# Layer 1 of a two-layer spectral network: turning the image tiles on VectorE in 32x32 blocks, and a float32 skip product on eight tiles of the TensorE array

## The chip, the cores and the metric

The program runs on the eight cores of one Trainium2 chip, one image of the batch on each, with no exchange between cores. Its time is the device time of the slowest core in microseconds (us), as the median of several runs. The names in this text: TensorE is PE (its weight loads are PEld), VectorE is DVE, ScalarE is ACT, GpSimd is POOL, and SyncE (SP) issues the transfers.

## What is computed

Each of two layers normalizes its input by groups of two channels, and adds to it a spectral convolution plus a skip product over the 64 channels. An image is 256 x 256 points with 64 channels in float32. Layer 1, the one that is changed, is in short:

```python
def _L1_conv_ref(x, conv, skip_kernel, skip_bias):
    x_ft = jnp.fft.rfftn(x, axes=(-3, -2))
    x_ft_trunc = x_ft[..., :MODES, :MODES, :]                      # 16 x 16 modes
    out_trunc = jnp.einsum('bxyi,xyio->bxyo', x_ft_trunc, w)
    ...                                                            # zeros elsewhere
    spectral = jnp.fft.irfftn(out_ft, s=spatial, axes=(-3, -2))
    skip = x @ skip_kernel + skip_bias
    return spectral + skip
...
x = x + _L0_conv_ref(_gn(x), ...)     # layer 0, with a silu around the sum
x = x + _L1_conv_ref(_gn(x), ...)     # layer 1
```

In the kernel the normalization is folded into the weights, and in layer 1 the residual `x +` too: the skip product takes x with the weights (identity + normalized kernel).

## The kernel before

The program has five stages: a first pass over x (statistics and forward transform), the mixing of the modes of layer 0, the pass that makes layer 0's output and at the same time transforms it forward, the mixing of layer 1, and the pass of layer 1. Seven of the eight image tiles of layer 0's output (32 image columns each, partition = image row in two blocks of 128, free = column and channel) stay on the chip in `tiles`; the eighth goes out and comes back.

The pass of layer 1 (`layer1_pass`) ends with the output: 64 chunks of one PSUM bank each (128 partitions x 512 float32), in 16 units of four chunks; a unit is stored as 1 MB. The partition of the output is (one of two neighbouring image columns, output channel), so x must come with channels on the partitions, while `tiles` has image rows there. Before the change a chunk is made so:

- PE transposes four 128x128 blocks of `tiles` into the bank `Tp` (L1202).
- ACT writes the fp16 high half `Th` of the scaled x (L1239), and DVE the fp16 rest `Tl` (L1269). x is bounded by a norm, from which the scale `q` (8 over a root) comes.
- PE sums into the bank `Rp`: high weights by high x (L1214), low weights by high x (L1215), the spectral part as two products of 256 columns of the rows `S16` (93 of them) with the table `G16` (L1218), and high weights by low x (L1222). The weights `Whi` and `Wlo` have the same 64x64 block twice on the diagonal.
- ACT (odd chunks, L1246) or DVE (even chunks, L1277) scales the bank into an output buffer, and SP stores the unit (L1182), the last two units chunk by chunk.

The rows `S16` come from 32 "S products" on PE (L565), each split on ACT (`s_high`, L573: high part `Sh`) and DVE (`s_split`, L580). Eight come ahead of the chunks, and the other 24 are set between the chunks of the first half, at the steps t = 4 to 15 and 17 to 28 (`S_AT`); the second half needs all of them. The order on each engine is written out by hand as a loop over steps t; each engine keeps it and waits on semaphores. The products of step t are evicted at step t + 4; the sums run three steps behind the transposes.

The mixing of layer 1 (`mixing(1)`) ends with a chain on DVE: it masks block products (`bring_out`, L642), reduces the squares that ACT made (L731), gets a norm through PE and a root through ACT, scales the weights (L739), splits them (L745, L746) and copies the last rows (L751). Then the pass begins.

Of the kernel before, what the change touches and what calls it, by code (L numbers as in the profile page):

```python
# [29 lines left out]
P = 128  # L30
# [25 lines left out]
XS = 8.0  # L56
# [81 lines left out]
def program(nc, x, xt, W0, b0, fw, conv, W1, b1, tab_d, tab_f32, tab_g, tab_join0, tab_join1, tab_r, out):  # L138
# [4 lines left out]
    with ctx:  # L143
# [24 lines left out]
        Whi = keep("Whi", [P, P], F16)  # L168
        Wlo = keep("Wlo", [P, P], F16)
# [418 lines left out]

        def mixing(layer, ahead, ahead_in):
# [4 lines left out]
            with ExitStack() as c:  # L594
# [5 lines left out]
                rq, norm = sb("rq", [P, 1]), sb("norm", [P, 1])  # L600
                wsq, wn = sb("wsq", [P, C]), sb("wn", [P, 1])
# [11 lines left out]
                Wt = sb("Wt", [P, C])  # L613
                Qf = rows32(KR)
# [18 lines left out]
                tables, join_in = sem("tables"), sem("join_loaded")  # L633
# [39 lines left out]
                def _(v):  # L673
# [32 lines left out]
                    v.wait_ge(norm_sems[layer][2], 2)  # L706
                    link(nc.vector.reciprocal(q[:, :], t1[:, :]))
                    link(nc.vector.tensor_scalar(q[:, :], q[:, :], XS, None, ALU.mult))
                    link(nc.vector.reciprocal(rq[:, :], q[:, :]))
                    if layer == 1:  # L710

                        link(nc.vector.tensor_tensor(Wt[:, :], ident[:, 0:C], ident[:, C:P], ALU.add))
                        link(nc.vector.tensor_scalar(Wt[:, :], Wt[:, :], rq[:, 0:1], None, ALU.mult))
                        link(nc.vector.tensor_tensor(rq[:, :], rq[:, :], r[:, :], ALU.mult))
                        link(nc.vector.scalar_tensor_tensor(out=Wt[:, :], in0=Wd[:, :], scalar=rq[:, 0:1], in1=Wt[:, :],
                                                            op0=ALU.mult, op1=ALU.add))
                    else:
                        link(nc.vector.tensor_scalar(Wt[:, :], Wd[:, :], r[:, 0:1], None, ALU.mult))
                    link(nc.vector.tensor_tensor(wsq[:, :], Wt[:, :], Wt[:, :], ALU.mult))
                    link(nc.vector.tensor_reduce(wn[:, :], wsq[:, :], AX.X, ALU.add))  # L720
                    link(nc.vector.tensor_tensor(bsq[:, :], beta[:, :], beta[:, :], ALU.mult))
                    link(nc.vector.tensor_reduce(bsum[:, :], bsq[:, :], AX.X, ALU.add))
                    link(nc.vector.tensor_tensor(wn[0:1, :], wn[0:1, :], bsum[:, :], ALU.add))
                    for weights in (Wskip,) if layer == 0 else (Whi, Wlo):
                        last = nc.vector.memset(weights[:, :], 0.0)
                    link(last)
                    bring_out(v)

# [620 lines left out]
```

## Time and profile before

| | before |
|---|---|
| runs | 383.94, 388.59, 389.32 us; median 388.59 us |
| profiled execution | 384.54 us; span of its slowest core 382.7 us |
| spans of the eight cores | 376.9 to 382.7 us; granted clock 0.890 to 0.919 |
| busy share of the span | PE 80%, PEld 54%, DVE 69%, ACT 53%, POOL 23% |
| HBM | 68.20 MB read, 18.87 MB written |

The span is cut into 40 equal slices of 9.6 us in the profile's page. Each digit is the busy share of a slice in tenths; the pass of layer 1 is in the slices from the 31st on.

```profile
PE   0678665829657889989899999549379999999995
DVE  0098499766103822577894998876598999987783
ACT  1013312442206636777656455534668899877773
PEclk9989999967886559999999999978859999999998
```

All times from the trace are microseconds from the start of the span of core 6, the slowest. An operation's duration reaches to its last result; operations of one engine overlap at their ends, so the distance from start to start tells how fast an engine gets through them.

### The profile page before, as it was taken

What the parts mean: (1) busy time and instruction counts of PE and PEld (TensorE: products, weight loads), DVE (VectorE), ACT (ScalarE), POOL (GpSimd) and SP (SyncE); (2) the same over time, 40 slices, a digit from 0 to 9 for tenths busy, and PEclk for the clock granted to TensorE, in tenths of its full rate; (3) what the DMA queues carried; (4) which work ended last, traced back from release to release, by engine and by line L of the source; (5) the groups of instructions that cost most, each with busy time, mean ns of one, the idle gap of its engine ahead of it and who ended that gap; (6) DMA issues with size and microseconds to landing.
All of it is one profiled execution on the core that took longest, in us unless ns stands there. A gap on an engine that the chain in (4) does not pass through costs nothing. (4 is left out here: it accounts for less than half of the span.)

```text
span 382.7 us, 6866 instructions; the slowest of 8 cores (376.9 to 382.7 us)
## 1 busy us (share of the span) xinstructions
PE 307.0 (80%) x2484; PEld 208.2 (54%) x2484; DVE 263.6 (69%) x834; ACT 204.5 (53%) x354; POOL 89.8 (23%) x86
## 2 busy tenths in 40 slices
PE   0678665829657889989899999549379999999995
PEld 0123322615323869768688776224177777777772
DVE  0098499766103822577894998876598999987783
ACT  1013312442206636777656455534668899877773
POOL 0000000021000237776787789200020000000000
PEclk9989999967886559999999999978859999999998
DMA  7997999999999715796957854806000865255547
GB/s 206 296 344 250 299 319 343 343 338 381 306 328 329 250 55 166 218 278 213 321 184 259 271 187 125 320 3 230 2 0 2 285 265 221 111 221 219 221 183 258
DMA packets 15094, 87.52 MB, mean 229 GB/s; under 512 B 1908, under 2 KB 2516, under 8 KB 7892
## 3 DMA queue, kind: packets, MB, share of 16 engines
q1 hardware_dynamic: 15060, 87.08, 67.3%
q8 instruction: 20, 0.33, 0.4%
q14 instruction: 14, 0.11, 0.1%
HBM read 68.20 MB, written 18.87 MB: 228 GB/s over the span
## 5 line engine op out<-in xcount | busy, mean ns | idle before, releaser
L1099 POOL TENSOR_TENSOR tiles<-tiles,act_out 128x512 f32<-128x512 f32 x64 | 80.4, 1272 | 33.0 <-ACT act_out L1065 32.5
L992 PE MATMUL Rp<-Wskip,xts 128*128 128x128 f32 x512 | 73.9, 291 | 5.0 <-DMA xts<-in_xt 2.9
L992 PEld LDWEIGHTS Rp<-Wskip,xts 128*128 128x128 f32 x512 | 70.8, 204 | 11.0 <-ACT act_out L1065 5.8
L227 DVE BATCH_NORM_STATS2 bst<-tiles 128x6 f32<-128x64 f32 (+1 forms) x352 | 57.4, 242 | 8.6 <-POOL tiles L1099 8.6
L227 DVE BATCH_NORM_STATS2 rows<-tiles 128x6 f32<-128x256 f32 x128 | 42.2, 410 | 26.5 <-DMA tiles<-in_x 26.5
L1065 ACT ACTIVATE act_out<-Rp,itau 128x512 f32<-128x512 f32 x64 | 43.6, 684 | 21.9 <-PE Rp L1004 21.0
L180 PE MATMUL Yp<-tiles,tab 128*64 128x512 f32 x128 | 33.7, 675 | 26.0 <-DMA Rt<-in_tab_r 13.0
L580 DVE TENSOR_TENSOR S<-Sp,Sh 99x512 f16<-99x512 f32 (+1 forms) x56 | 38.2, 681 | 23.8 <-ACT Sh L573 23.5
L1269 DVE SCALAR_TENSOR_TENSOR Tl<-Tp,q,Th 128x512 f16<-128x512 f32 x64 | 47.3, 742 | 9.2 <-ACT Th L1239 9.1
L1239 ACT ACTIVATE Th<-Tp,q 128x512 f16<-128x512 f32 x64 | 43.7, 684 | 12.6 <-PE Tp L1202 11.9
L573 ACT ACTIVATE Sh<-Sp,tab 99x512 f16<-99x512 f32 (+1 forms) x56 | 38.1, 684 | 11.1 <-PE Sp L565 9.1
L1202 PE MATMUL Tp<-tab,tiles 128*128 128x128 f32 x256 | 39.8, 281 | 0.1
L180 PEld LDWEIGHTS Yp<-tiles,tab 128*64 128x64 f32 x128 | 9.5, 154 | 48.7 <-DMA tiles<-in_x 18.8
L467 ACT ACTIVATE xts<-Yp 128x512 f32<-128x512 f32 x16 | 9.6, 597 | 49.0 <-PE Yp L180 49.0
L1202 PEld LDWEIGHTS Tp<-tab,tiles 128*128 128x128 f32 x256 | 31.1, 145 | 3.8 <-DVE Tl L1269 0.5
L565 PE MATMUL Sp<-D,rows 96*99 96x64 f16 (+3 forms) x320 | 26.8, 225 | 6.5 <-DVE rows L546 6.5
L565 PEld LDWEIGHTS Sp<-D,rows 96*99 96x99 f16 (+1 forms) x320 | 25.4, 141 | 9.8 <-DVE rows L546 7.3
L768 ACT ACTIVATE rows<-Ob_m 128x512 bf16<-128x512 f32 x16 | 10.0, 627 | 37.5 <-DVE Ob_m L642 37.2
L642 DVE TENSOR_TENSOR Ob_m<-Op_m,tab 128x512 f32<-128x512 f32 x16 | 10.9, 690 | 25.0 <-PE Op_m L834 24.9
L1004 PE MATMUL Rp<-S,G 99*128 99x512 f16 x64 | 25.1, 399 | 1.5 <-DVE S L580 1.5
L1218 PE MATMUL Rp<-G,S 93*128 93x256 f16 x128 | 24.6, 273 | 0.0
L1214 PE MATMUL Rp<-Th,Whi 128*128 128x512 f16 x64 | 24.3, 380 | 0.1
(180 smaller groups left out, 387.2 us busy)
## 6 DMA issues: line engine op xcount, KB each, us to landing
tiles<-in_x SPq DMA_DIRECT2D x11, 2048.0 KB, 19.2
xts<-in_xt SPq DMA_DIRECT2D x32, 512.0 KB, 5.3
out<-xts SPq DMA_DIRECT2D x10, 1024.0 KB, 4.0
tiles<-in_fw SPq DMA_DIRECT2D x4, 2048.0 KB, 19.1
more_weights_ahead<-in_fw SPq DMA_DIRECT2D x3, 2048.0 KB, 33.9
S<-in_conv SPq DMA_DIRECT2D x6, 1024.0 KB, 7.3
out<-rows SPq DMA_DIRECT2D x4, 1024.0 KB, 4.0
xts<-in_fw SPq DMA_DIRECT2D x1, 2048.0 KB, 15.2
```

What stands on the lines that cost most here:

```text
L180: last = nc.tensor.matmul(bank[rows * t:rows * t + rows, :], Fh[:, hb, 0:rows], tile[:, hb].rearrange("p (w c) -> p w c", c=C)[:, wide * j ...
L227: return nc.vector.bn_stats(bst[:, st, g, :], tiles.rearrange("p t b (w c) -> p (t b w) c", c=C)[:, :, 2 * g:2 * g + 2])
L565: last = nc.tensor.matmul(bank[0:K3, width * u:width * u + width], Q16[:, o0 + u].rearrange("p a k -> p (a k)"), D16[:, P * half + w0:P * ...
L573: return nc.scalar.activation(Sh[0:K3, n % 2, :].rearrange("p (w o) -> p w o", o=o), bank[0:K3, :].rearrange("p (o w) -> p w o", o=o), ACT ...
L580: return nc.vector.tensor_tensor(S16[0:K3, half, w0:w0 + width, o0:o0 + o], bank[0:K3, :].rearrange("p (o w) -> p w o", o=o), Sh[0:K3, n % ...
L992: last = nc.tensor.matmul(Rp[ch % BR][:, P * i:P * i + P], xts[:, u % XT, P * wp:P * wp + P], Wskip[:, :], start=i == 0, stop=False)
L1004: nc.tensor.matmul(Rp[t % BR][:, :], G16[0:K3, P * hb:P * hb + P], S16[0:K3, t // HC, w0:w0 + 8, :].rearrange("p w c -> p (w c)"), start=F ...
L1065: nc.scalar.activation(act_out[:, ch % AO, :], Rp[ch % BR][:, :], ACT.Silu, scale=itau[:, 0:1])\
L1099: nc.gpsimd.tensor_tensor(chunk(ch), chunk(ch), act_out[:, ch % AO, :], ALU.add).then_inc(x1_ready, 1)
L1202: last = nc.tensor.transpose(Tp[t % BT][:, P * i:P * i + P], tiles[:, SLOT1[st], hb, P * wp:P * wp + P], ident)
L1239: nc.scalar.activation(Th[:, t % NT, :], Tp[t % BT][:, :], ACT.Copy, scale=q[:, 0:1]).then_inc(th_ready, 1)
L1269: nc.vector.scalar_tensor_tensor(out=Tl[:, t % NT, :], in0=Tp[t % BT][:, :], scalar=q[:, 0:1], in1=Th[:, t % NT, :], op0=ALU.mult, op1=ALU ...
```

## The change

In layer 1 the four PE transposes, the fp16 halves of x and the three products with them go. Instead DVE turns each 128x512 piece of `tiles` in place, in blocks of 32x32 (`turn_tile`). A block then holds 32 channels on its partitions and 32 image rows along them. Of a turned tile each quarter of the partitions (a row group of the array) has image rows of its own and the channels in two halves, k = 0 and 1. The float32 skip product takes, for each k, the four row groups and two column groups (the even and the odd image columns) as eight tiles of 32 x 64 of the array. Since a row group has output rows of its own, each row group writes a bank of its own: a unit is four banks that are finished together. The spectral part comes first into each bank, now as eight products of 64 columns, as a bank holds eight pairs of columns and a quarter of the rows.

The six banks `Rp` take turns; ACT evicts all chunks except the second of each unit from unit 8 on and the very last, which DVE evicts. The four chunks of a unit go to strided places of the output buffer, and every unit is stored whole. The norm no longer takes in the weights, and the scale `q` of x is gone. The weights are f32, scaled by `tau` into `Wskip` in one operation; GpSimd copies them beforehand, quarter by quarter, to where the row groups read them (`Wq`). Two tiles are turned already in mixing 1, before its last reduction.

The core of the diff:

```diff
+        def turn_tile(j):
+            st, half, hb, part = j // SCH, j // 4 % 2, j // 2 % 2, j % 2
+            block = tiles[:, SLOT1[st], hb, 2 * CH * half + CH * part:2 * CH * half + CH * part + CH]
+            return nc.vector.transpose(block, block)
...
                     bring_out(v)
+                    if layer == 1:
+                        for j in range(TURNED_EARLY):
+                            turn_tile(j).then_inc(turned_tiles, 1)
 
                     v.wait_ge(squared, PARTS)
...
-                    link(nc.vector.tensor_scalar(Wt[:, :], Wt[:, :], tau[:, 0:1], None, ALU.mult))
...
-                        link([nc.vector.tensor_copy(Whi[h, h], Wt[h]) for h in halves][-1])
-                        link([nc.vector.tensor_tensor(Wlo[h, h], Wt[h], Whi[h, h], ALU.subtract) for h in halves][-1])
+                        v.wait_ge(by_quadrant, 1)
+                        link(nc.vector.tensor_scalar(Wskip[:, :], Wq[:, :, :].rearrange("p k c -> p (k c)"), tau[:, 0:1], None, ALU.mult))
...
-                BT, BR, NT, OU, LAG = 3, 3, 5, 3, 3
+                BR, OU, LAG = 6, 3, 4
...
+                def by_dve(g):
+                    return g // UC >= UNITS // 2 and g % UC == 1 or g == NCH - 1
...
+                            st, half, quadrant = t // SCH, t // UC % HB, t % UC
+                            if t in S_NEEDED:
+                                pe.wait_ge(s_done, S_NEEDED[t])
+                            if t >= BR:
+                                wait_out(pe, t - BR)
+                            for wp in range(8):
...
+                                nc.tensor.matmul(Rp[t % BR][:, C * wp:C * wp + C].rearrange("p (b h) -> p b h", b=HB),
+                                                 S16[0:K3, t // HC, w0:w0 + 2, :].rearrange("p w c -> p (w c)"),
+                                                 G16[0:K3, :].rearrange("p (b q h) -> p b q h", b=HB, q=4)[:, :, quadrant],
+                                                 start=wp == 0, stop=False)
+                            if quadrant == 3:
+                                pe.wait_ge(turned_tiles, t + 1)
+                                for k in range(2):
+                                    for quadrant in range(4):
+                                        rows = slice(32 * quadrant, 32 * quadrant + 32)
...
+                                        for odd in range(2):
+                                            last = nc.tensor.matmul(
+                                                Rp[(t - 3 + quadrant) % BR][C * odd:C * odd + C, :].rearrange("p (w b h) -> p w b h", w=8, b=HB),
+                                                Wq[rows, k, :], xv[:, odd, k], start=False, stop=k == 1)
+                                        if k == 1:
+                                            last.then_inc(z_ready, 1)
...
+                        g = t - LAG
+                        if 0 <= g < NCH and not by_dve(g):
+                            to, bank = put_out(act, g)
+                            nc.scalar.activation(to, bank, ACT.Copy, scale=itau[:, 0:1]).then_inc(out_act, 1)
...
+                        j = t + TURNED_EARLY
+                        if TURNED_EARLY <= j < NCH:
...
+                            turn_tile(j).then_inc(turned_tiles, 1)
```

What it moves, first on PE in the pass of layer 1, in its first half. In these rows the name before the arrow is what is written, with its bank's number, and behind it what is read; the size is that of the output. Before, two chunks with an S product between them:

```order
L1202 MATMUL Tp1_2<-tab,tiles 128x128 x4
L1214 MATMUL Rp1_2<-Th_2,Whi 128x512
L1215 MATMUL Rp1_2<-Th_2,Wlo 128x512
L1218 MATMUL Rp1_2<-G16,S16_2 128x256 x2
L1222 MATMUL Rp1_2<-Tl_2,Whi 128x512
L565 MATMUL Sp1_2<-D16,rows 93x128 x4
L1202 MATMUL Tp2_2<-tab,tiles 128x128 x4
```

With the change, the second unit from its third bank on (S products now stand at L563, the spectral part at L1212, the skip at L1224):

```order
L1212 MATMUL Rp0_2<-G16,S16_2 128x64 x8
L563 MATMUL Sp0_2<-D16,rows 93x64 x8
L1212 MATMUL Rp1_2<-G16,S16_2 128x64 x8
L1224 MATMUL Rp4_2<-tiles,Wskip 64x512 x2
L1224 MATMUL Rp5_2<-tiles,Wskip 64x512 x2
L1224 MATMUL Rp0_2<-tiles,Wskip 64x512 x2
L1224 MATMUL Rp1_2<-tiles,Wskip 64x512 x2
```

The work on x stands in one piece at the end of a unit, after the spectral part of all four banks. The four skip rows are k = 0; four more, for k = 1, follow on the same banks, and the S product of that step comes behind them.

Then DVE in the same stretch. Before, residues (L1269), S splits (L580) and evictions (L1277):

```order
L1269 SCALAR_TENSOR_TENSOR Tl<-Tp_2,q,Th 128x512
L580 TENSOR_TENSOR S_2<-Sp_2,Sh 93x64x8
L1269 SCALAR_TENSOR_TENSOR Tl<-Tp_2,q,Th 128x512
L1277 TENSOR_SCALAR xts<-Rp_2,itau 128x512
L580 TENSOR_TENSOR S_2<-Sp_2,Sh 93x64x8
```

With the change, from the end of the first half into the second:

```order
L591 STREAM_TRANSPOSE tiles<-tiles 128x512
L578 TENSOR_TENSOR S_2<-Sp_2,Sh 93x128x4
L591 STREAM_TRANSPOSE tiles<-tiles 128x512 x9
L1273 TENSOR_SCALAR rows<-Rp_2,itau 128x16x32
L591 STREAM_TRANSPOSE tiles<-tiles 128x512 x4
L1273 TENSOR_SCALAR xts<-Rp_2,itau 128x16x32
```

A turn and a split alternate in the first half; in the second four turns stand between two evictions.

Last DVE at the end of mixing 1. Before:

```order
L642 TENSOR_TENSOR Ob_m<-Op_m,tab 128x4x128 x8
L731 TENSOR_REDUCE norm_m<-squares_m 128x1
L732 TENSOR_TENSOR norm_m<-norm_m,wn_m 128x1
L734 TENSOR_SCALAR t<-Mp_m 128x1
L736 RECIPROCAL tau<-t 128x1
L737 TENSOR_SCALAR tau<-tau 128x1
L738 RECIPROCAL itau<-tau 128x1
L739 TENSOR_SCALAR Wt_m<-Wt_m,tau 128x64
L745 CAST Whi<-Wt_m 64x64 x2
L746 TENSOR_TENSOR Wlo<-Wt_m,Whi 64x64 x2
L751 COPY rows<-Jp_m 32x64x4 x2
```

With the change:

```order
L647 TENSOR_TENSOR Ob_m<-Op_m,tab 128x4x128 x8
L591 STREAM_TRANSPOSE tiles<-tiles 128x512 x2
L728 TENSOR_REDUCE norm_m<-squares_m 128x1
L729 TENSOR_TENSOR norm_m<-norm_m,bsum_m 1x1
L731 TENSOR_SCALAR t<-Mp_m 128x1
L733 RECIPROCAL tau<-t 128x1
L734 TENSOR_SCALAR tau<-tau 128x1
L735 RECIPROCAL itau<-tau 128x1
L741 TENSOR_SCALAR Wskip<-Wq_m,tau 128x128
L746 COPY rows<-Jp_m 32x64x4 x2
```

The two turns have come in ahead of the reduction, and one scaling stands where a scaling, two casts and two differences stood.

## Rows read from the trace of the kernel before

**Rows 1.** Stretches: us, busy per engine (instructions), granted clock, DMA share, GB/s.
```profile
300.00:310.00 10.00, 10.00 (x93) 7.78 (x92) 9.78 (x16) 9.25 (x17) 0.00 (x0) 1.00 0.93 323
350.00:360.00 10.00, 10.00 (x72) 7.43 (x71) 7.90 (x12) 7.40 (x12) 0.00 (x0) 1.00 0.51 211
```

**Rows 2.** Timeline (start, length) and L1222 (min/median/max ns, first and last start).
```profile
287.09 0.69 DVE L580 TENSOR_TENSOR S<-Rp,Sh 93x512 f16<-93x512 f32 x1 [0.21 <-ACT Sh L573]
...
L1222 PE MATMUL Rp<-Tl,Whi x64: 379/380/382, 289.6 to 377.9; 128*128 128x512 f16 x64
...
337.13 0.38 PE L1222 MATMUL Rp<-Tl,Whi 128*128 128x512 f16 x1
```

**Rows 3.** Timeline of PE, one chunk of the second half.
```profile
350.19 0.38 PE L1222 MATMUL Rp<-Tl,Whi 128*128 128x512 f16 x1
...
350.41 0.60 PE L1202 MATMUL Tp<-tab,tiles 128*128 128x128 f32 x4
...
351.28 0.38 PE L1218 MATMUL Rp<-G,S 93*128 93x256 f16 x2
...
351.50 0.38 PE L1222 MATMUL Rp<-Tl,Whi 128*128 128x512 f16 x1
```

**Rows 4.** Timeline of DVE in the first half.
```profile
306.77 0.73 DVE L1269 SCALAR_TENSOR_TENSOR Tl<-Tp,q,Th 128x512 f16<-128x512 f32 x1
307.49 0.69 DVE L580 TENSOR_TENSOR S<-Sp,Sh 93x512 f16<-93x512 f32 x1
308.10 0.74 DVE L1269 SCALAR_TENSOR_TENSOR Tl<-Tp,q,Th 128x512 f16<-128x512 f32 x1
308.76 0.74 DVE L1277 TENSOR_SCALAR rows<-Rp,itau 128x512 f32<-128x512 f32 x1
```

**Rows 5.** Timeline of ACT in the first half.
```profile
312.58 0.68 ACT L573 ACTIVATE Sh<-Sp,tab 93x512 f16<-93x512 f32 x1
313.15 0.68 ACT L1239 ACTIVATE Th<-Tp,q 128x512 f16<-128x512 f32 x1
```

**Rows 6.** Timeline of PE in layer 0, a transform on four column tiles.
```profile
160.86 0.39 PE L565 MATMUL Sp<-D,rows 96*99 96x128 f16 x4
...
161.18 1.07 PE L180 MATMUL Fp<-tiles,tab 128*32 128x512 f32 x8
...
162.18 0.39 PE L1004 MATMUL Rp<-S,G 99*128 99x512 f16 x1
```

**Rows 7.** Timeline of PE in layer 1, an S product of eight.
```profile
291.17 0.51 PE L565 MATMUL Sp<-D,rows 96*93 96x64 f16 x8
```

**Rows 8.** DVE by line and shape: busy us, mean ns, idle before.
```profile
L227 DVE BATCH_NORM_STATS2 rows<-tiles 128x6 f32<-128x256 f32 x128 | 42.2, 410 | 26.5 <-DMA tiles<-in_x 26.5
...
L227 DVE BATCH_NORM_STATS2 bst<-tiles 128x6 f32<-128x64 f32 x192 | 24.7, 211 | 2.7 <-POOL tiles L1099 2.6
...
L283 DVE TENSOR_TENSOR bst<-bst 128x384 f32<-128x384 f32 x1 | 0.7, 703 | 0.0
```

**Rows 9.** DMA issues after 288 us: KB each, median us to landing.
```profile
out<-xts SPq DMA_DIRECT2D x10, 1024.0 KB, 4.0
```

**Rows 10.** Stretches around two changes of the clock, columns as Rows 1.
```profile
248.00:252.00 4.00, 1.61 (x23) 1.28 (x20) 3.69 (x14) 0.60 (x1) 0.00 (x0) 1.00 0.01 3
252.00:256.00 4.00, 1.65 (x20) 1.11 (x20) 2.07 (x14) 0.80 (x4) 0.00 (x0) 0.80 0.00 0
...
133.00:136.00 3.00, 3.00 (x24) 3.00 (x24) 1.38 (x2) 1.21 (x2) 0.00 (x0) 0.50 0.01 4
```

**Rows 11.** Timeline of DVE at the end of mixing 1.
```profile
268.81 0.69 DVE L642 TENSOR_TENSOR Ob_m<-Op_m,tab 128x512 f32<-128x512 f32 x1 [0.89 <-PE Op_m L834]
...
270.29 0.16 DVE L731 TENSOR_REDUCE norm_m<-squares_m 128x1 f32<-128x8 f32 x1 [0.79 <-ACT rows L768]
...
272.53 0.26 DVE L739 TENSOR_SCALAR Wt_m<-Wt_m,tau 128x64 f32<-128x64 f32 x1
...
273.73 0.86 DVE L751 COPY rows<-Jp_m 32x256 f32<-32x256 f32 x2
```

**Rows 12.** Timeline, the last eviction.
```profile
378.27 0.69 ACT L1246 ACTIVATE xts<-Rp,itau 128x512 f32<-128x512 f32 x1 [1.05 <-PE Rp L1222]
```

More of the change, by code:

```diff
@@ L55 @@
 EPS = 1e-5
-XS = 8.0
+TURNED_EARLY = 2
 PARTS = M // 2
@@ L703, in _ @@
                             link(last, f"modes{a}")
[L706 to L709, printed above, removed]
                     if layer == 1:
                         link(nc.vector.tensor_tensor(Wt[:, :], ident[:, 0:C], ident[:, C:P], ALU.add))
[L713 to L716, printed above, removed]
+                        link(nc.vector.scalar_tensor_tensor(out=Wt[:, :], in0=Wd[:, :], scalar=r[:, 0:1], in1=Wt[:, :],
+                                                            op0=ALU.mult, op1=ALU.add), "weights")
@@ L724, in _ @@
-                    for weights in (Wskip,) if layer == 0 else (Whi, Wlo):
-                        last = nc.vector.memset(weights[:, :], 0.0)
-                    link(last)
+                    if layer == 0:
+                        link(nc.vector.memset(Wskip[:, :], 0.0))
                     bring_out(v)
+                    if layer == 1:
+                        for j in range(TURNED_EARLY):
+                            turn_tile(j).then_inc(turned_tiles, 1)
                     v.wait_ge(squared, PARTS)
@@ L760, in _ @@
                             scale_sign(nc.gpsimd, a, 1).then_inc(signs, 1)
+                    else:
+                        pool.wait_ge(dv, at["weights"])
+                        for quadrant in range(4):
+                            for k in range(2):
+                                rows = slice(32 * quadrant, 32 * quadrant + 32)
+                                last = nc.gpsimd.tensor_copy(Wq[rows, k, :], Wt[32 * k:32 * k + 32, :])
+                        last.then_inc(by_quadrant, 1)
                 @block.scalar
@@ L1187, in _ @@
                     for s in range(OU):
-                        last = sum(UC - 1 for u in (UNITS - 2, UNITS - 1) if u % OU == s)
-                        sp.wait_ge(stored[s], 16 * (len(range(s, UNITS, OU)) + last))
+                        sp.wait_ge(stored[s], 16 * len(range(s, UNITS, OU)))
                 @block.tensor
@@ L1194, in _ @@
                         if 0 <= t < NCH:
-                            st, k = t // SCH, t % SCH
-                            if k == 0 and st >= SLOTS:
-                                pe.wait_ge(loaded[SLOT1[st]], 16)
-                            wait_past(pe, tl_ready, t - BT + 1)
-                            for i in range(4):
-                                wp, hb = 2 * k + i // HB, i % HB
-                                last = nc.tensor.transpose(Tp[t % BT][:, P * i:P * i + P],
-                                                           tiles[:, SLOT1[st], hb, P * wp:P * wp + P], ident)
@@ new lines, in _ @@
+                            if quadrant == 3:
+                                pe.wait_ge(turned_tiles, t + 1)
+                                for k in range(2):
+                                    for quadrant in range(4):
+                                        rows = slice(32 * quadrant, 32 * quadrant + 32)
+                                        xv = tiles[rows, SLOT1[st]].rearrange("p b (n w two k h) -> p n two k w b h",
+                                                                              n=2, w=8, two=2, k=2)[:, half]
+                                        for odd in range(2):
[4 more added lines that the diff above has]
+                                            last.then_inc(z_ready, 1)
```

115 lines of the change are left out of this document (41 added, 74 removed).

## The prediction

> **What bounds the kernel now.** I read the stretches of layer 1 first, then its marks in order of time, then PE, DVE and ACT chunk by chunk. In the stretches [rows 1] PE is busy 10.00 of 10 us early and late at a granted clock of 1.00; DVE is full early (9.78) and not late (7.90); the stores take half of the DMA engines' time. The marks [rows 2] give the stage: the last early S row is split by 287.09 + 0.69 = 287.8, the sum of chunk 0 starts at 289.6, that of chunk 31 at 337.13, that of chunk 63 at 377.9. So the first half takes (337.13 - 289.6)/31 = 1.53 us a chunk, the second (377.9 - 337.13)/32 = 1.27.
>
> In the second half TensorE sets the pace: one chunk's last product starts 1.31 us after the one before [rows 3], of which four transposes take 0.44 and the rest 4 x 512 columns at about 0.215 each. In the first half VectorE does: back to back its operations start 0.61 to 0.72 us apart [rows 4], and a chunk has one residue, one S split and half an eviction, 0.69 + 0.61 + 0.33 = 1.6. ScalarE's operations start 0.57 apart [rows 5].
>
> **The change, part by part.** A unit is four banks, so old chunk times count four times: 6.1 us a unit in the first half, 5.1 to 5.2 in the second.
>
> *TensorE.* Gone from a unit are 16 transposes and 12 products with fp16 x. S now comes as 32 products of 64 columns, eight to a bank. Such products, with 93-column weights, start (0.51 - 0.2)/7 = 0.044 us apart [rows 7], bounded by the weight load; half of a 128-column product, 0.027, is the other end, which 128-column fp16 weights may approach, since they hide under 256 columns without a gap [rows 3]. I take 0.031, 0.25 us a bank (ends 0.22 and 0.36). The f32 skip is 16 matmuls of two passes, 32 passes of 512 columns. Layer 0 shows eight such passes on four column tiles: 1.07 us [rows 6], that is two rounds of 2 x 0.215 = 0.43 and 0.2 until the last result, so four tiles work at once. Entering and leaving that mode costs about 0.1 each: the last full-array product before it starts at 161.03 and streams 0.055, the tiles start at 161.18; they stream till 162.05, the next product starts at 162.18 [rows 6]. No row has row tiles. With all eight tiles at once the skip is 4 x 0.43 + 0.1 + 0.2 = 2.05 us until its results stand; with the row groups in turn it is 4 x 1.72 + 0.3 = 7.2. I take 2.05, since the nearest row packs four tiles without loss. [...]
>
> *VectorE.* Gone: 64 residues and 23 of 32 evictions. New: 64 in-place turns, 128x512 f32 from SBUF to SBUF, of which no row exists. BN_STATS goes from 0.211 at 64 elements to 0.410 at 256 [rows 8], so 0.68 at 512; the f32 product of 128x384 took 0.703, so 0.94 at 512 is the upper end, 0.55 (512 at BN's slope) the lower. I take 0.68, which starts 0.62 apart. First half, per unit: 4 x (0.62 + 0.61) = 4.9 us; second: 4 x 0.62 + 0.66 = 3.1. Neither binds, if PE's loop below is right.
>
> *ScalarE.* Gone: 64 high halves. It now evicts 55 chunks instead of 32, so per unit of the first half 8 operations x 0.57 = 4.6 us, in the second three evictions, 1.7.
>
> *The loop of the first half.* PE's order is: S of bank 3, skip, S product, S, S product, S, ... (the order shown with the change). From the skip's end to the next: S product till ScalarE can read 0.5; high part 0.6, the eviction it must do first 0.6, the next high part 0.65 (ScalarE keeps its order); VectorE's split 0.7; the product that waits for that split's bank 0.3; S of the last bank 0.25; skip 2.05. Sum 5.65 us against 6.1 before. Six banks, not eight, cost nothing here, since the first eviction is out before.
>
> *The loop of the second half.* Eviction 0.7 plus 0.1 until seen, two S parts that waited for it 0.45, skip 2.05, a link 0.1: 3.4 us against 5.2. DVE's 3.1 is just below. A store of 1 MB lands in 4.0 us [rows 9], and at a DMA share of 0.51 the engines moved 211 GB/s [rows 1], so a full share is 410 GB/s, 2.6 us per MB: under 3.4, with three output buffers.
>
> *Around it.* In mixing 1 two turns now stand between the last block product (268.81 + 0.69 = 269.50) and the reduction at 270.29 [rows 11]: 1.24 us, so 0.45 late. Scaling and splitting of the weights, 272.53 to 273.73, becomes one operation of 0.3: 0.9 less. Layer 0 loses one 0.26 operation. Net -0.6. [...] VectorE's three norm operations ahead of the block products fall away at no gain: the late ones wait for the load of the weights. At the end a 1 MB store replaces four of 256 KB: last evictions 1.5, issue and landing 4.4, 6.0 in all; before, from the last product's result at 378.2 to the end 382.7, 4.5 [rows 2, 12].
>
> **The sum.** S ready at 287.2. The clock is low there as before: S of unit 0 1.8, its skip at half speed 3.7, so 292.7; units 1 to 7, 7 x 5.65, less 1.3 in the two that lack a product, plus 1.0 while the clock comes back: 331.9. Before, chunk 31 stood at 337.5. Units 8 to 15: 8 x 3.4 + 0.3 = 27.5: 359.4. Tail 6.0: 365.4, a gain of 17.3 in 382.7. The profiled execution took 384.54, so the sum gives 367.2. That execution is 4.05 below the median of the runs shown (388.59); I put the forecast 2 above the sum: **369 us**.
>
> **The rivals.**
>
> *The clock stays low.* Price: the skip 1.72 and two waiting S parts 0.4 longer, 2.1 us a unit; over all units 16 x 2.1 less the 2.7 counted, 31: 400 us; in the first half alone 13 more: 382. For it: PE now waits for evictions in every unit, and with 1.61 of 4 us busy, then 1.65, the clock fell from 1.00 to 0.50 within 252 to 256 [rows 10]; in 133 to 136 it stayed at 0.50 with PE busy 3.00 of 3. Against: at low clock the work of a unit fills nearly all its time, as it did before the rise at 288; at high clock PE is still busy some 3.5 of 5.65 us. [...] Chance 0.14, two thirds of it partial.
>
> *Row tiles don't run side by side* (the other side). Place: the eight matmuls under one k, whose row groups must each write another bank. Price: 5.1 us a unit if they go in turn, 16 x 5.1 = 82: 451 us; with four at once 1.72 x 16 = 28: 397. It decides from a skip of about 3.2 us (17.3/16 more than 2.05): above, the kernel is slower. For it: no row shows row tiles. Against: column tiles lose nothing. Chance 0.10.
>
> *The turn is a slow operation.* At twice 0.62, 1.25, VectorE binds: first half 4 x (1.25 + 0.61) = 7.4, second 0.66 + 5.0 = 5.7; 294 + 7 x 7.4 + 8 x 5.7 + 6 = 397, 399 as forecast is put. Break-even lies near 0.95, the upper end. Chance 0.07.
>
> *The gain is covered by a transfer.* If stores with all cores at it move only 211 GB/s, as now, a unit takes 5.0 us and the second half gives back 13: 382. Against: slices above 320 GB/s [rows 1]. Chance 0.06.
>
> The forecast case has 0.63; it runs from 358 (no loss at the 32 mode changes, -3; S at 0.22, -1; the three links of 0.1 in each loop overlapped, -5; a median as close to the profiled execution as the sum, -2) to 382 (a skip of 2.7 because the eight tiles lose a quarter of their rounds, +10; S at 0.36, +3).
>
> **Range and chances.** 358 to 392: this leaves out a low clock throughout, row groups in turn and the slow turn. A measurement of this kernel tells about 2% from no change. Faster by over 2% (below 381): the forecast case, 0.63, and some of the partial cases, 0.08: 0.71. Within 2%: 0.11. Slower: 0.18.
>
> **What would show it.** The profile after should show the turns at about 0.68 us; a group of 32 f32 passes spread over some 1.9 us, eight starting together; skips 5.65 us apart early and 3.4 late; granted clock 1.00 from about 293; DVE not full late. Skips of over 3 us, turns of 0.95 or more, or a clock of 0.50 beyond 300 would make the prediction wrong; a first half still at 6.1 with PE waiting for splits would mean that the ring through ScalarE and VectorE is mis-sized.

## The result, and the profile after

The changed kernel takes **372.33 us** (median of four runs, 371.1 to 375.79), against 388.59 us for the three runs of before shown above; the comparison gives a ratio of 0.964, 95% interval 0.9585 to 0.9691. Ratios leave out executions in which the cores of a die ran disturbed, as a fourth run of before, 416.89 us; the medians in us below keep them. The changed kernel is faster. The execution profiled took 375.79 us, the longest of the four, with a span of 374.0 on its slowest core, core 5.

The profile page's groups of the new operations: the turns (L591), the skip (L1224), the spectral part (L1212) and the evictions by ScalarE (L1244); columns are busy us, mean ns of one | idle before.

```profile
L1224 PE MATMUL Rp<-tiles,Wskip 32*64 32x512 f32 x512 | 42.0, 775 | 0.7 <-DVE tiles L591 0.7
L591 DVE STREAM_TRANSPOSE tiles<-tiles 128x512 f32<-128x512 f32 x64 | 41.1, 680 | 0.0
L1244 ACT ACTIVATE xts<-Rp,itau 128x512 f32<-128x512 f32 x38 | 24.4, 685 | 17.9 <-PE Rp L1224 17.9
L1212 PE MATMUL Rp<-G,S 93*128 93x64 f16 x512 | 25.6, 205 | 5.0 <-DVE S L578 2.1
```

A turn takes 0.68 us, just as the estimate had it. One unit of the second half on core 6, in the timelines of PE, ACT and DVE (start, length, and in brackets the idle time before and what ended it), answers to [rows 3]:

```profile
344.95 1.97 PE L1224 MATMUL Rp<-tiles,Wskip 32*64 32x512 f32 x32
346.85 0.64 PE L1212 MATMUL Rp<-G,S 93*128 93x64 f16 x16
347.67 0.64 PE L1212 MATMUL Rp<-G,S 93*128 93x64 f16 x16 [0.18 <-ACT xts L1244]
348.24 1.97 PE L1224 MATMUL Rp<-tiles,Wskip 32*64 32x512 f32 x32
...
346.93 1.84 ACT L1244 ACTIVATE xts<-Rp,itau 128x512 f32<-128x512 f32 x3 [1.45 <-PE Rp L1224]
...
347.66 2.48 DVE L591 STREAM_TRANSPOSE tiles<-tiles 128x512 f32<-128x512 f32 x4
```

The skip's 32 passes fit in 1.97 us, and a unit takes 348.24 - 344.95 = 3.29 us, where it took four times 1.27 before [rows 2, 3]. The loop closes as forecast: the first eviction starts when the skip's results stand (346.93), lasts 0.69, the S parts of two banks that waited for it come at 347.67 and take 0.57 until the next skip, which takes 1.97.

The first half on the same core, answering to [rows 4, 5]: ScalarE waits once a unit for the S product that stands behind the skip, and one of the skips there is long.

```profile
304.63 1.98 PE L1224 MATMUL Rp<-tiles,Wskip 32*64 32x512 f32 x32
306.54 0.42 PE L563 MATMUL Sp<-D,rows 96*93 96x128 f16 x4
...
307.00 0.68 ACT L571 ACTIVATE Sh<-Sp,tab 93x512 f16<-93x512 f32 x1 [0.93 <-PE Sp L563]
...
321.31 3.16 PE L1224 MATMUL Rp<-tiles,Wskip 32*64 32x512 f32 x32
328.14 1.98 PE L1224 MATMUL Rp<-tiles,Wskip 32*64 32x512 f32 x32 [0.40 <-DVE tiles L591]
```

The stretches name the reason for the long one, and for the slowest core. Columns as in [rows 1]; first three of core 6, then three of core 5:

```profile
310.00:320.00 10.00, 7.68 (x148) 4.61 (x132) 8.49 (x15) 8.17 (x15) 0.00 (x0) 1.00 0.53 218
320.00:330.00 10.00, 7.90 (x116) 3.97 (x116) 7.67 (x14) 5.94 (x11) 0.00 (x0) 0.83 0.34 138
340.00:350.00 10.00, 9.47 (x200) 4.90 (x192) 9.56 (x16) 5.53 (x9) 0.00 (x0) 1.00 0.77 316
...
286.00:293.00 7.00, 5.89 (x73) 3.03 (x74) 3.83 (x7) 0.68 (x2) 0.00 (x0) 0.50 0.01 2
320.00:330.00 10.00, 8.63 (x108) 4.88 (x116) 7.50 (x14) 6.99 (x12) 0.00 (x0) 0.63 0.25 105
340.00:350.00 10.00, 9.77 (x176) 4.57 (x160) 7.01 (x12) 4.56 (x8) 0.00 (x0) 0.81 0.68 276
```

In the first half, where PE is busy 7.7 of 10 us (before, 10.00 [rows 1]), the granted clock falls from 1.00 to 0.50 for a few microseconds at a time (on core 6 it is 0.50 from 320.5 to 323.5), and a skip caught by it takes 3.1 to 3.7 us. On cores 4 and 5 it also stands at 0.81 from about 300 on wherever it isn't at 0.50, and in the second half a skip takes 2.36 and a unit 3.75 us there. PE on core 5, early and late:

```profile
287.11 1.89 PE L1212 MATMUL Rp<-G,S 93*128 93x64 f16 x32 [2.09 <-DVE S L578]
288.93 3.71 PE L1224 MATMUL Rp<-tiles,Wskip 32*64 32x512 f32 x32
...
...
350.80 2.36 PE L1224 MATMUL Rp<-tiles,Wskip 32*64 32x512 f32 x32
354.55 2.36 PE L1224 MATMUL Rp<-tiles,Wskip 32*64 32x512 f32 x32
```

Set beside the prediction's marks, from the starts and ends of the skips of both cores:

| stage, us | prediction | core 6 | core 5 |
|---|---|---|---|
| unit 0: first S part to the skip's results | 5.5 | 5.2 | 5.5 |
| units 1 to 7 | 39.2 | 40.0 | 45.2 |
| units 8 to 15 | 27.5 | 26.7 | 30.3 |
| tail | 6.0 | 6.8 | 5.9 |
| sum | 78.2 | 78.7 | 86.9 |

On core 5 the first S part began at 287.11, forecast 287.2, but over the eight cores it began between 282.05 and 288.55, so this agreement says little; the 8.7 us more are 6.0 in the first half and 2.8 in the second, both with the granted clock below 1.00.

### The profile page after: what moved, and what is told of

Same layout as the page of the kernel before. It is cut to its first block and busy times, and to the rows that moved or that the text cites. A ratio compares the mean times of both kernels' runs of the same rounds, so it can differ in the third digit from the quotient of the medians.

```text
span 374.0 us, 7568 instructions; the slowest of 8 cores (362.7 to 374.0 us)
## 1 busy us (share of the span) xinstructions
PE 291.6 (78%) x2932; PEld 181.6 (49%) x2932; DVE 240.0 (64%) x790; ACT 177.9 (48%) x313; POOL 91.7 (25%) x94
## 5 line engine op out<-in xcount | busy, mean ns | idle before, releaser
L178 PE MATMUL Yp<-tiles,tab 128*64 128x512 f32 x128 | 35.0, 700 | 26.4 <-DMA Rt<-in_tab_r 14.3
L1224 PE MATMUL Rp<-tiles,Wskip 32*64 32x512 f32 x512 | 42.0, 775 | 0.7 <-DVE tiles L591 0.7
L591 DVE STREAM_TRANSPOSE tiles<-tiles 128x512 f32<-128x512 f32 x64 | 41.1, 680 | 0.0
L563 PE MATMUL Sp<-D,rows 96*99 96x64 f16 (+3 forms) x320 | 28.7, 233 | 10.5 <-DVE rows L544 5.3
L563 PEld LDWEIGHTS Sp<-D,rows 96*99 96x99 f16 (+1 forms) x320 | 24.5, 146 | 19.3 <-DVE S L578 9.1
L1244 ACT ACTIVATE xts<-Rp,itau 128x512 f32<-128x512 f32 x38 | 24.4, 685 | 17.9 <-PE Rp L1224 17.9
L1212 PE MATMUL Rp<-G,S 93*128 93x64 f16 x512 | 25.6, 205 | 5.0 <-DVE S L578 2.1
L1212 PEld LDWEIGHTS Rp<-G,S 93*128 93x128 f16 x512 | 21.1, 105 | 16.2 <-issue 9.6
L672 POOL TENSOR_TENSOR rows<-Xall,rs_m 128x128 f32<-128x128 f32 x4 | 1.7, 420 | 84.5 <-DVE rs_m L692 84.5
```

Source lines behind the costliest of these rows:

```text
L178: last = nc.tensor.matmul(bank[rows * t:rows * t + rows, :], Fh[:, hb, 0:rows], tile[:, hb].rearrange("p (w c) -> p w c", c=C)[:, wide * j ...
L563: last = nc.tensor.matmul(bank[0:K3, width * u:width * u + width], Q16[:, o0 + u].rearrange("p a k -> p (a k)"), D16[:, P * half + w0:P * ...
L591: return nc.vector.transpose(block, block)
L1212: nc.tensor.matmul(Rp[t % BR][:, C * wp:C * wp + C].rearrange("p (b h) -> p b h", b=HB), S16[0:K3, t // HC, w0:w0 + 2, :].rearrange("p w c ...
L1224: last = nc.tensor.matmul(Rp[(t - 3 + quadrant) % BR][C * odd:C * odd + C, :].rearrange("p (w b h) -> p w b h", w=8, b=HB), Wq[rows, k, :] ...
L1244: nc.scalar.activation(to, bank, ACT.Copy, scale=itau[:, 0:1]).then_inc(out_act, 1)
```

## The experiments

In the tables and texts, "units 0 to 7" is the time from the start of unit 0's skip to that of unit 7's, the mean over the eight cores of the profiled execution. Runs e1 to e4, e5 to e8, and e9 to e11 were each made on one chip together; there before had 384.94, 383.57 and 382.89 us. e12 was made later, beside a median of before of 383.13.

### e1: the changed kernel again

> The changed kernel once more, as the base of the three that follow on the same chip. Expected: 371 to 374 us, a cycle of 3.3 us a unit in the second half on cores at granted clock 1.00, and again one to three stretches of some 3.4 us at a lower granted clock between 297 and 335 us on each core, if these belong to this order of work and not to one execution.

Measured: 369.29 us, ratio 0.962 [0.9533, 0.9708]; units 0 to 7 take 42.8 us. No core shows 0.81 in the second half: its units take 3.29 us on all eight. The long skips of the first half come again, one to five on each core after unit 0. So they belong to this order of work; 0.81 on two cores does not come with every execution.

### e2: the order of the eight tiles

```diff
-                                for k in range(2):
-                                    for quadrant in range(4):
+                                for quadrant in range(4):
+                                    for k in range(2):
```

> The sixteen f32 products of a unit's skip are issued with the row group outermost (both halves of x of one group, then the next group) instead of the half of x outermost. The same products, the same weights, banks and waits. Theory: products overlap only with neighbours in the order of issue that use other tiles; in this order two tiles work side by side (the two column halves of one group) and the next group starts when the last product of the one before is under way, so a skip takes 5 to 7 us instead of 1.97; the second half's cycle goes from 3.3 to 6.5 to 8.5 us, the first half's from 5.65 to 9 to 10, the time to 420 to 460 us. Rival: the engine sends a product to any free tile whatever its place in the order; skips stay at 2.0 us and the time at 372.

Measured: 371.77 us, ratio 0.9667 [0.9587, 0.9748], no change against e1. Core 0 of e2, first with the stretch cut after 342.5, then whole:

```profile
342.09 0.72 PE L1224 MATMUL Rp<-tiles,Wskip 32*64 32x512 f32 x8
...
342.09 2.01 PE L1224 MATMUL Rp<-tiles,Wskip 32*64 32x512 f32 x32
```

The theory fell. Eight passes start at once, by 342.2, although the first eight issued all belong to one row group and two tiles; a product that waits for its own tile doesn't hold up those behind it for other tiles. The price of a worse order is 0.04 us a skip. With two tiles at work at a time the 32 passes would take some 16 x 0.43 = 6.9 us, an estimate with the 0.43 of [rows 6]; measured are 2.01.

### e3: the S product ahead of the skip

```diff
                             if quadrant == 3:
+                                product(t)
                                 pe.wait_ge(turned_tiles, t + 1)
...
-                        if t in S_AT:
+                        if t < 0 or t % UC != 3:
+                            product(t)
```

> In the step that ends a unit the S product is issued ahead of the skip instead of behind it. Theory: in the first half the loop is set by the S ring (product, high part by ScalarE, split by VectorE, two banks), and the product behind the skip reaches ScalarE about 1.1 us late each unit; ahead of the skip it isn't late, and the first half's unit goes from 5.65 us to about 5.1, some 3 to 4 us in all: 368.5 us. Rival: TensorE then waits ahead of the skip for the split of the bank, so the skip comes as much later as ScalarE gains, and VectorE's and ScalarE's evictions behind it too: 371 to 374 us, no change.

Measured: 371.18 us, ratio 0.9652 [0.9578, 0.9726]; undisturbed units 5.59 us. The rival holds. ScalarE in e3, core 1, two units:

```profile
309.03 0.69 ACT L1249 ACTIVATE xts<-Rp,itau 128x512 f32<-128x512 f32 x1 [0.81 <-PE Rp L1234]
314.63 0.69 ACT L1249 ACTIVATE rows<-Rp,itau 128x512 f32<-128x512 f32 x1 [0.85 <-PE Rp L1234]
```

The pause is still there, now ahead of an eviction instead of a high part. So it is not the side on which the product stands that makes it. That the length of the skip between two S products does is what e5 tries.

### e4: the S parts of the first half computed twice

```diff
-                            for wp in range(8):
+                            twice = t < HC and quadrant < 3
+                            for filler, wp in [*((f, wp) for f in ((1, 0) if twice else (0,)) for wp in range(8))]:
...
-                                                 start=wp == 0, stop=False)
+                                                 start=wp == 0 or bool(filler), stop=bool(filler))
```

> In the first half each of the first three quadrants' S parts is computed twice into the same bank (24 more fp16 products a unit, about 0.9 us of TensorE's time, placed where it otherwise waits for a split). Theory: the falls of the granted clock in the first half come with TensorE's pauses there; with them filled the granted clock stays at 1.00 from about 294 us on, one to three skips per core take 2.0 instead of 3.2 to 3.7 us, and the first half, bound by the S ring, gets no longer: 2 to 4 us less, 369 to 370 us. Rival A: the falls come whatever TensorE does there, and the additional work lengthens the unit by up to 0.9 us: 373 to 380 us. Rival B: the falls go, but the additional work costs as much: 372.

Measured: 366.09 us, ratio 0.9559 [0.9472, 0.9647], 3.2 us less than e1 by the medians and 2.3 by the ratios, whose intervals overlap; the first theory, which the traces bear out. Core 1 of e4, the skips of units 0, 1, 6 and 7, and a stretch:

```profile
283.55 3.46 PE L1225 MATMUL Rp<-tiles,Wskip 32*64 32x512 f32 x32
290.14 1.97 PE L1225 MATMUL Rp<-tiles,Wskip 32*64 32x512 f32 x32
...
318.04 1.98 PE L1225 MATMUL Rp<-tiles,Wskip 32*64 32x512 f32 x32
323.67 1.98 PE L1225 MATMUL Rp<-tiles,Wskip 32*64 32x512 f32 x32 [0.40 <-DVE tiles L591]
...
300.00:310.00 10.00, 9.28 (x201) 6.21 (x202) 8.48 (x15) 8.16 (x15) 0.00 (x0) 1.00 0.79 296
```

PE is busy 9.3 of 10 us instead of 7.7, the clock stays at 1.00, and the units take 5.63 us (318.04 to 323.67), no longer than the undisturbed ones without the additional work. After unit 0 six cores have no long skip and two have one; units 0 to 7 take 40.0 us instead of 42.8. Ahead of the first skip the repeats do cost 1.3 us: its four S parts take 3.1 instead of 1.8. The later runs confirm the theory. In the four profiles with all S products and no repeats (the first, e1, e2, e3) the clock falls again to 0.50 between the second skip and the second half on each of the 32 cores, one to five times; in the eight with them it does so on four of 64, once each. The pauses of PE in the first half thus bring the falls of the clock, and these cost about 3 us of units 0 to 7.

### e5: the S product between the two halves of the skip

```diff
                                 for k in range(2):
+                                    if k == 1:
+                                        product(t)
                                     for quadrant in range(4):
```

> As the kernel that computes the S part twice (e4), and the S product of a unit's last step goes between the two halves of its skip (behind the eight products of the first half of x, ahead of the eight of the second). Theory: the first half's loop is ScalarE's chain of high parts and evictions, a start every 0.57 us, interrupted once a unit by 0.93 us because the skip of 1.97 us lies between two S products, longer than the 1.14 us of one high part and one eviction; moved ahead of the skip the pause only moves (e3: 5.59 us a unit instead of 5.63), but split in two pieces of about 1.0 us the skip fits, and most of the pause goes: a unit of 4.8 to 5.1 us instead of 5.63, 4 us less over the first half than e4, about 362 us. Rival: TensorE has no such room (it is busy 0.9 of the time with the parts computed twice), or the banks of the ring, not the skip, make the pause: 5.6 us a unit and 366 us as e4.

Measured: 365.33 us, ratio 0.9532 [0.9491, 0.9573]; units of 1.40 + 4.04 = 5.44 us, units 0 to 7 38.7 us. The time is the rival's, and the unit lies between theory and rival: 0.2 us less, of the 0.6 or more expected. Core 3 of e5, one unit of the first half:

```profile
308.34 1.12 PE L1236 MATMUL Rp<-tiles,Wskip 32*64 32x512 f32 x16
309.38 0.42 PE L563 MATMUL Sp<-D,rows 96*93 96x128 f16 x4
309.74 1.11 PE L1236 MATMUL Rp<-tiles,Wskip 32*64 32x512 f32 x16
310.79 0.64 PE L1222 MATMUL Rp<-G,S 93*128 93x64 f16 x16
311.26 0.40 PE L563 MATMUL Sp<-D,rows 96*93 96x128 f16 x4
311.50 0.63 PE L1222 MATMUL Rp<-G,S 93*128 93x64 f16 x16
...
310.86 0.69 ACT L1251 ACTIVATE rows<-Rp,itau 128x512 f32<-128x512 f32 x1 [0.33 <-PE Rp L1236]
311.70 0.68 ACT L571 ACTIVATE Sh<-Sp,tab 93x512 f16<-93x512 f32 x1 [0.15 <-PE Sp L563]
```

The one pause of ScalarE became two short ones: it still waits 0.33 us for the skip's own results, which now come 0.4 us later, and 0.15 for a product. Eight operations at 0.57 are 4.6 us, so by this count no other order on PE alone brings a unit below that.

### e6: repeated early products

```diff
+                            if n < S_EARLY:
+                                for again in range(2):
+                                    s_product(Rp[0], Q16, n, S_OPS[n][0])
```

> As e5, with two more kinds of repeated work: each of the eight early S products is followed by itself twice into a bank that nobody reads (16 times 0.25 to 0.5 us, in the about ten microseconds before the first S part, where TensorE otherwise waits for the rows), and the S part is computed twice in the first unit of the second half too. Theory: the granted clock is then back at 1.00 when the first S parts come (in e4 the clock came back only 1 to 4 us into them: four S parts took 3.2 us and the first skip 2.5 to 3.7 us, against 1.3 and 1.97 at clock 1.00), which makes the first unit 1.5 to 3 us shorter, and the last fall of two cores near 327 us, 1.6 us, goes: 2 to 4 us less than e5. Rival: the repeated products delay the real ones, whose results ScalarE waits for in that stretch, and the first S part comes 1 to 3 us later: no gain.

Measured: 374.8 us (369.99 to 394.65), ratio 0.9682 [0.9607, 0.9758], against e5's 0.9532 about 6 us worse by the ratios. The rival holds, and was undersized. Core 3 of e6, the early products on PE, and ScalarE waiting for each:

```profile
280.66 5.31 PE L563 MATMUL Rp<-D,rows 96*93 96x64 f16 x64
...
284.72 0.68 ACT L571 ACTIVATE Sh<-Rp,tab 93x512 f16<-93x512 f32 x1 [1.24 <-PE Rp L563]
286.64 0.68 ACT L571 ACTIVATE Sh<-Sp,tab 93x512 f16<-93x512 f32 x1 [1.24 <-PE Sp L563]
```

Three products for one take 1.92 us at a granted clock of 0.50 (284.72 to 286.64), more than ScalarE and VectorE need for one, so PE became the bound there. The first skip, a mean of 285 us into the span in e5, comes at 291, and still takes 2.5 to 3.7 us.

### e7: no turns

```diff
-                            turn_tile(j).then_inc(turned_tiles, 1)
...
-                                pe.wait_ge(turned_tiles, t + 1)
```

> As e4, with VectorE's turns left out in layer 1's loop (the skip reads x as it lies, so its part of the output is another): VectorE has 2.5 us less a unit. Theory, for the second half: its unit of 3.29 us is TensorE's sum (skip 1.95, S parts 1.34) and VectorE's 3.1 lies beside it, so it stays at 3.29. For the first half: ScalarE's chain and the pause at the skip set 5.63 us, VectorE's turns lie beside it, so it gets shorter by 0.3 us at most: 364 to 366 us. Rival: VectorE is the hidden bound of either half; the first half falls to 5.0 us or the second to 3.1 or less: 4 to 7 us less.

Measured: 365.89 us, ratio 0.954 [0.9487, 0.9592], e4's time. The second half's units stay at 3.29 us on every core, so the turns lie beside other work there; VectorE has room, if little, as e11 shows. In the first half the turns are not quite free. Most units take 5.56 us instead of 5.63, two are 0.3 and 0.5 us shorter, and from unit 1's skip to unit 7's it is 1.0 us less. VectorE on core 3 of e4:

```profile
313.61 0.69 DVE L578 TENSOR_TENSOR S<-Sp,Sh 93x512 f16<-93x512 f32 x1 [0.76 <-ACT Sh L571]
314.21 0.70 DVE L591 STREAM_TRANSPOSE tiles<-tiles 128x512 f32<-128x512 f32 x1
314.84 0.65 DVE L578 TENSOR_TENSOR S<-Sp,Sh 93x512 f16<-93x512 f32 x1
```

The second split follows the turn without a gap, and PE waits for that split before its next product. Without the turn the split waits 0.46 us for ScalarE's high part instead, so the two ways through the ring differ by less than 0.1 us a unit.

### e8: no late S products

```diff
+                S_AT = {t: n for n, t in enumerate(range(-S_EARLY, 0))}
+                S_NEEDED = {0: S_EARLY}
```

> The changed kernel with the 24 later S products, their high parts and splits left out in layer 1 (the S parts read the block of the eight early ones throughout, so the spectral part of the output is another); no repeated S parts. Theory: the first half is set by the S ring and not by the skip; without it all units but the first take the second half's 3.3 to 3.6 us (TensorE's sum), the first half gets some 14 us shorter, and the granted clock stays at 1.00 since TensorE no longer pauses: 354 to 358 us. Rival: the stores (1 MB a unit, 2.6 us each by the sum of the prediction) and the loads of x, which then share 3.3 us in the first half, hold the banks and tiles: units of 4.5 to 5 us, 362 to 366 us.

Measured: 358.9 us, ratio 0.9339 [0.9276, 0.9403], 10 us less than e1's (taken by the ratios, 0.028 of 384, 11). Units 0 to 7 take 30.6 us instead of 42.8: the ring of the S products sets the first half, as forecast (e8 takes this work off all three engines, so it doesn't tell which of them). All units of the first half but the first, one more, and on four cores one at a clock of 0.50 take 3.64 us. ScalarE on core 7 of e8, and the stretch around the exception:

```profile
295.10 2.42 ACT L1246 ACTIVATE xts<-Rp,itau 128x512 f32<-128x512 f32 x4 [1.22 <-PE Rp L1226]
301.51 2.42 ACT L1246 ACTIVATE xts<-Rp,itau 128x512 f32<-128x512 f32 x4 [3.99 <-DMA out<-xts]
...
294.00:304.00 10.00, 6.53 (x136) 3.38 (x128) 7.24 (x13) 4.84 (x8) 0.00 (x0) 1.00 1.00 374
```

There the stores do hold the output buffers once, while the loads of x run beside them: the rival's mechanism, at one unit, which is 2.3 to 4.2 us longer. At a DMA share of 1.00 the engines moved 374 GB/s in this stretch, 2.8 us a MB.

### e9 and e10: repeated products only where PE waited

```diff
+                            if n in (1, S_EARLY - 1):
+                                for again in range(2):
+                                    s_product(Rp[0], Q16, n, S_OPS[n][0])
...
-                            twice = t < HC and quadrant < 3
+                            twice = t < HC + 4 and quadrant < 3
```

> The kernel of e5 once more, as the base for e10 on the same chip: 364 to 367 us, units of 5.44 us in the first half (1.40 and 4.04 between the halves of the skips) and 3.29 in the second, the first skips still slow (2.6 to 3.7 us).

> As e5, with repeated S products only in the two places where TensorE waited longest before layer 1's loop: twice behind the second early product (2.3 us of waiting for the rows in e4) and twice behind the eighth (2.1 us of waiting for the splits), some 1.5 us each at clock 0.50; and the S part computed twice in the first unit of the second half too. Theory: unlike in e6 no real product is held up, so the first S part begins as early as in e5, and the granted clock is back at 1.00 earlier, for the first S parts or the first skip: 1.5 to 3 us less than e5, 362 to 364 us. Rival: these pieces are too short or too late to bring the clock back sooner, and the first skip still takes 2.6 to 3.7 us: 365 to 366 us, as e5.

Measured: e9 (e5 again) 366.53 us, ratio 0.9546 [0.9492, 0.9599]; e10 364.85 us, 0.9542 [0.9483, 0.9601]. The first skip of e10 takes 2.5 to 2.7 us on six of eight cores and a mean of 2.8, against 3.4 in e9: the theory's direction. The medians differ by 1.7 us, the ratios by nothing: inconclusive. On three cores of e10 a unit in the middle of the first half takes 0.6 to 1.5 us longer at a granted clock of 1.00; what it waits for is not shown.

### e11: two more turns a unit

```diff
+                            if j >= HC and j % UC == 0:
+                                part = 2 * CH * (j // 4 % 2)
+                                wait_past(v, spared, 2 * (j - HC) // UC)
+                                for other in range(2):
+                                    nc.vector.transpose(spare[:, other], tiles[:, SLOT1[st], 0, part:part + CH]).then_inc(spared, 1)
```

> As e4, with two more turns a unit in the second half, into a place that nobody reads: VectorE's work there goes from 3.1 us a unit to 4.3. Theory: TensorE's 3.29 us binds the second half and VectorE lies only 0.2 us below it, so the unit takes VectorE's sum, 4.3 us (eight units times 1.0: about 8 us more than e4, 373 to 375 us). Rival: VectorE still has slack beside TensorE, the evictions and not its turns are what is waited for, and the unit stays under 3.6 us: 366 to 369 us.

Measured: 372.89 us, ratio 0.9735 [0.9692, 0.9779]: just under the theory's 373 to 375, and by the ratios 6.7 us more than e4. VectorE and PE on core 1 of e11, one unit of the second half:

```profile
342.71 0.70 DVE L1280 TENSOR_SCALAR rows<-Rp,itau 128x512 f32<-128x512 f32 x1
343.34 1.29 DVE L1275 STREAM_TRANSPOSE spare<-tiles 128x512 f32<-128x512 f32 x2
344.56 2.45 DVE L591 STREAM_TRANSPOSE tiles<-tiles 128x512 f32<-128x512 f32 x4
346.93 0.71 DVE L1280 TENSOR_SCALAR xts<-Rp,itau 128x512 f32<-128x512 f32 x1
...
347.69 0.41 PE L1214 MATMUL Rp<-G,S 93*128 93x64 f16 x8 [0.75 <-DVE xts L1280]
```

A unit takes 346.93 - 342.71 = 4.22 us, VectorE's sum without a gap, and PE now waits 0.75 us for its eviction. Less the two turns, 1.22, VectorE's own work is 3.0 us a unit: the turns cost nothing with 0.3 us to spare.

### e12: no repeats in the first unit

```diff
-                            twice = t < HC + 4 and quadrant < 3
+                            twice = UC <= t < HC + 4 and quadrant < 3
```

> As e10, but the S part isn't repeated in the first unit, which all wait for: in e10 56 products stood ahead of the first skip where 32 are needed, 3.17 us against 1.89. Theory: the first skip starts 1.3 us earlier and the granted clock comes back no later in the program, so about 1 us of it stays: 363.5 us. Rival: those repeats were what brought the clock back for the first skip (2.6 us in e10 on most cores); without them it takes 3.7 us again, and the time is 364 to 366 us, as e10.

Measured: 363.99 us (median of six, 362.89 to 364.84), ratio 0.9492 [0.9441, 0.9543]. The four S parts ahead of the first skip take 1.89 us again, 1.3 less, and the skip a mean of 3.15 against 2.8: part of the gain goes back, as the rival has it, and 0.9 us stays, about the theory's 1. Against e10 the intervals overlap. With e5's order and the repeats in place this version is the fastest of all that were run and compute the reference: 5% below the kernel before, and by the ratios 1.3 to 1.5% below the changed kernel (0.962 in e1, 0.9638 at first, its interval wholly above this one; that of e1 still touches it).

## Why the prediction held, and where it missed

369 us were forecast and 372.3 measured, in the range of 358 to 392 and in the forecast case. Part of that closeness is luck. The forecast stood on a median of before of 388.59 and so meant 19.6 us less; 16.3 were measured at first, and 15.7 in e1, where 369.29 meets the number beside a before of 384.94.

- *The skip, 2.05 us.* 1.97. Its 16 products are 32 passes in the trace, as the four of layer 0's row are eight. The eight tiles work side by side, the step for which no row existed: of the skip at 344.95 eight passes have started by 345.0, as four of layer 0's eight by 161.2. The nearest row, four column tiles without loss [rows 6], was the right guide. No run shows the 2.7 us at the upper end of the forecast case: at a granted clock of 1.00 the skip takes 1.97 us, in e2's order 2.01.
- *The S parts, 0.25 us a bank.* 0.23: with 128-column weights sixteen products take 0.64 us until their results and eight 0.41 (e11), so they start 0.029 apart, where the 93-column ones of [rows 7] start 0.044 apart.
- *The turn, 0.68 us, 0.62 apart.* 0.68, and 0.60 apart (2.48 for four). The slope of another VectorE operation carried over, for this one size. In the second half the turns hide, as e7 and e11 show: VectorE's work is 3.0 us a unit (forecast 3.1) beside 3.29.
- *The second half, 3.4 us a unit.* 3.29 at clock 1.00, by the chain given: eviction, two S parts, skip.
- *The first half, 5.65 us a unit.* 5.63 undisturbed, and e8 shows that the S ring sets it. The way through the ring is another than the sum's: split, turn, split on VectorE, where the sum had an eviction and a second high part on ScalarE. So "neither binds" was wrong by a hair for VectorE, and the sum held because the two ways are nearly equal (e7: 5.56).
- *Stores.* Hidden as forecast, but nearer than put: 2.8 us a MB in e8 instead of the estimate of 2.6 from [rows 1].
- *Around it.* The terms given add up to 0.7 less, not the 0.6 put down. From the last block product to the last early split they come to 0.45 less; the means of the eight cores there are 18.28 us before and 18.12 with the change, 0.16 less, and 0.40 less in e1.
- *The tail, 6.0.* 5.9 to 6.8 on the two cores.
- **The step that missed: "plus 1.0 while the clock comes back", and with it the granted clock of 1.00 from about 293.** The clock came back by then but fell again, for one to five skips on each core in e1, since PE now pauses in each unit of the first half. Two of the signs that the prediction named as proving it wrong did come: skips of over 3 us, and a clock of 0.50 beyond 300. On core 6 of the first profile the one unit so hit after the first takes 7.2 us from result to result instead of 5.63. The rows for this stood among the rivals [rows 10]: partly busy PE, falling clock; so "the clock stays low" came true in part, and the time stayed in range because few units were hit. The price belonged partly into the sum, not whole into a rival. Taken away in e4 it is worth 2.8 us of units 0 to 7 and 3.2 of median (369.29 to 366.09). In the profiled execution it is most of the 6.0 of core 5's first half; the 2.8 of its second half are a granted clock of 0.81, which no step had.

What stays open: why two cores were at 0.81 in the execution profiled first, while core 6 of the same die stayed at 1.00 in the same stretch (340 to 350 above).

## What to carry to other kernels

Where a new form of an operation has no row, cost it from the nearest row that shares its mechanism (four tiles for eight, another streaming operation for the turn), and keep the loop as a closed chain of links: here both loops came within about 0.1 us, though in the first half another way through the ring was the longest, so write down the next longest too. When a change takes work off a full TensorE, count in the sum that its clock may fall in the pauses it leaves (here from 1.00 to 0.50 where PE was busy 7.7 of 10 us); filling them with repeated products cost nothing inside the loop (5.63 us a unit either way) and gave about 3 us back, but only where nobody waited for TensorE (e4 against e6; 1.3 us ahead of the first skip). The next gain in the first half lies with ScalarE, VectorE and the products' ring, worth up to 11 us by e8, and hardly with the turns (1.0 us by e7) or the order of the skip.

## What was not expected of the hardware

- Products for different tiles of the array overlap fully in both orders of issue that were tried: 2.01 us for 32 passes issued group by group, 1.97 interleaved.
- Two cores of a die stood at a granted clock of 0.81 while another core of that die stood at 1.00; the skip then took 2.36 us instead of 1.97. Low means on one pair of cores come in executions that weren't profiled too: cores 6 and 7 in e1's longest, 377.94 us (0.831 and 0.843), cores 4 and 5 in e2's, 381.26 us (0.836 and 0.823), where cores 4 and 5 of the first profile have 0.848 and 0.838.
- Splitting the skip in two is cheap. In e5 skip and product take 310.79 - 308.34 = 2.45 us; less 1.90 for a whole skip (346.85 - 344.95 above) and 0.24 for a product between S parts (311.50 - 311.26), two more changes between full array and tiles cost 0.31, 0.15 each, near the 0.1 read from layer 0 [rows 6].
- An eviction by ScalarE to places 32 elements long and strided takes 0.685 us, as one to a dense place does [rows 12].
